# Graph network kernel: the first linear layer moved ahead of the first convolution

## The diff under test

The layer norm now writes its rows to ACC instead of the store ring. PE turns them tile by tile (ACT copies the turned tile out of PSUM between two normed tiles), multiplies by W1, and DVE copies the product to the ring XR, which SP stores to `conv1_t`; W1 is loaded behind the first chunk of X. The first convolution so sums rows that are already multiplied. When DVE closes a tile of it, it works out that tile's in-degree factor by itself, on one column (a shift and a subtraction for a first guess, then four Newton rounds of four steps), scales, adds the bias, and does ReLU times the out-degree factor. ACT issues the stores to `conv2_t` when it has made the last one-hot: six chunks, then six tiles, then the last tile. The old stage between the convolutions is gone; DVE zeroes ACC there in place of POOL, and does its 49 additions (BETB to X) after that.

```diff
@@ -23,6 +23,7 @@
 AX = mybir.AxisListType
 FAR = 1.0e6
 EPS = 1.0e-5
+HALF_EXPONENTS = 0x5F3759DF
 IN_RANGE = "computed on the chip from counts, within its range for any input"
 
 
@@ -632,13 +633,14 @@
                 sp.wait_ge(z(f"net_added{k}"), 16 * (NT // 2))
             for c in range(NCH):
                 sp.dma_start(X[:, c * CH:(c + 1) * CH, :], nodes(x2_t, c)).then_inc(z(f"x_in{c}"), 16)
-            for to, a in ((GW1, gW1), (GW2X[:, :, 0:D], gW2)):
-                sp.dma_start(to, a.rearrange("(c p) d -> p c d", p=P)).then_inc(z("tail_in"), 16)
+                if c == 0:
+                    sp.dma_start(GW1, gW1.rearrange("(c p) d -> p c d", p=P)).then_inc(z("gw1_in"), 16)
+            sp.dma_start(GW2X[:, :, 0:D], gW2.rearrange("(c p) d -> p c d", p=P)).then_inc(z("tail_in"), 16)
             for to, a in ((GB1B, gb1), (GB2X[:, 0:D], gb2), (GAMB, gamma), (BETB, beta), (FB2B, fb2)):
                 sp.dma_start(to, row1(a, D)).then_inc(z("tail_in"), 16)
             sp.dma_start(FWRB, row1(fwr.rearrange("d o -> (d o)"), D)).then_inc(z("tail_in"), 16)
             for c in range(NCH):
-                sp.wait_ge(*norms("ln3", "norm", c + 1))
+                sp.wait_ge(z("lin1"), (c + 1) * CH)
                 sp.dma_start(nodes(conv1_t, c), XR[:, c % 2, :, :]).then_inc(z(f"rows_out{c % 2}"), 16)
             def arrived(tag, k):
 
@@ -668,9 +670,6 @@
             sp.wait_ge(z("p1_mm"), NI)
             sp.dma_start(fw2a, fw2[0:HC5 * P, :].rearrange("(c p) d -> p c d", p=P)).then_inc(z("fw_in"), 16)
             sp.dma_start(fw2b, fw2[HC5 * P:H, :].rearrange("(c p) d -> p c d", p=P)).then_inc(z("fw_in"), 16)
-            for c in range(NCH):
-                sp.wait_ge(z("relu1"), (c + 1) * CH)
-                sp.dma_start(nodes(conv2_t, c), XR[:, c % 2, :, :]).then_inc(z(f"rows_out{c % 2}"), 16)
 
             for r in range(0, T - 1, 2):
                 v = table_offsets(SP_, ROW_P[:, r:r + 1], T - 2)
@@ -809,12 +808,8 @@
             pool.wait_ge(z("bsrc_set"), 1)
             gathers("p1", conv1_t)
 
-            pool.wait_ge(z("di_y"), 1)
-            for c in range(NCH):
-                pool.wait_ge(z("tile_tr"), T + (c + 1) * CH)
-                g.memset(ACCf[:, c * CH * (D + 1):(c + 1) * CH * (D + 1)], 0.0).then_inc(z("acc_zero"), 1)
-            for k in range(2):
-                pool.wait_ge(*rows_out(k, 2))
+            pool.wait_ge(z("early_out"), 16 * (NCH - 1))
+            pool.wait_ge(z("last_out"), 32)
             pool.wait_ge(z("p1_mm"), NI)
             gathers_by_rank(conv2_t)
 
@@ -931,9 +926,10 @@
                 if c < NCH:
                     ln_std("ln3", c)
                 if c >= 1:
-                    if c >= 3:
-                        act.wait_ge(*rows_out((c - 1) % 2, 1, (c - 1) // 2))
-                    ln_apply("ln3", c - 1, lambda i: X[:, (c - 1) * CH + i, :], lambda i: XR[:, (c - 1) % 2, i, :])
+                    ln_apply("ln3", c - 1, lambda i: X[:, (c - 1) * CH + i, :], lambda i: ACC[:, (c - 1) * CH + i, 0:D], 0,
+                             (lambda t: evacuate("c1", t - CH)) if c > 1 else None)
+            for t in range(T - CH, T):
+                evacuate("c1", t)
             def target_hots(tag):
 
                 def distances(i):
@@ -953,17 +949,13 @@
                     a.activation(OHP[:, i % OHR:i % OHR + 4, :], DIST[:, i % 8:i % 8 + 4, :], ACT.Relu, scale=-1.0,
                                  bias=ONES[:, 0:1]).then_inc(z("conv_oh"), 4)
             target_hots("p1")
-            inv_root("di", RM)
-            evacuate("c1", 0)
-            for t in range(T):
-                if t + 1 < T:
-                    evacuate("c1", t + 1)
-                c = t // CH
-                act.wait_ge(z("lin1"), t + 1)
-                if c >= 2 and t % CH == 0:
-                    act.wait_ge(*rows_out(c % 2, 2, c // 2))
-                a.activation(XR[:, c % 2, t % CH, :], ZB[:, t % 2, :], ACT.Relu, scale=DO[:, t:t + 1]
-                             ).then_inc(z("relu1"), 1)
+            for c in range(NCH - 1):
+                act.wait_ge(z("hidden"), (c + 1) * CH)
+                act.dma_start(nodes(conv2_t, c), ACC[:, c * CH:(c + 1) * CH, 0:D]).then_inc(z("early_out"), 16)
+            for first, end in ((T - CH, T - 1), (T - 1, T)):
+                act.wait_ge(z("hidden"), end)
+                act.dma_start(conv2_t[first * P:end * P, :].rearrange("(t p) d -> p t d", p=P), ACC[:, first:end, 0:D]
+                              ).then_inc(z("last_out"), 16)
 
 
             def transposed2(j):
@@ -1676,13 +1668,22 @@
 
             def tile_sums(tag):
 
+                v.wait_ge(z("tail_in"), 7 * 16)
                 v.memset(GC[:, :, D:D + 1], 1.0).then_inc(z("conv_one"), 1)
                 for t in range(T):
                     done = NI if t == T - 1 else v.value_load(ROW_I[:, t:t + 1], min_val=1, max_val=NI)
                     v.wait_ge(z(f"{tag}_mm"), done)
                     bank = ps[t % BANKS][:, 0:D + 1]
-                    step(v.tensor_copy(ACC[:, t, :], bank))
+                    deg, low, root = RM[:, t:t + 1], T1[:, t:t + 1], DI[:, t:t + 1]
+                    step(v.tensor_scalar(deg, bank[:, D:D + 1], 1.0, None, ALU.max))
+                    step(v.tensor_scalar(low.bitcast(I32), deg.bitcast(I32), 1, None, ALU.arith_shift_right))
+                    step(v.tensor_scalar(root.bitcast(I32), low.bitcast(I32), -1.0, float(HALF_EXPONENTS), ALU.mult, ALU.add))
+                    for _ in range(4):
+                        newton(root, low, deg, 0.0)
+                    step(v.scalar_tensor_tensor(ACC[:, t, 0:D], bank[:, 0:D], root, GB1B, ALU.mult, ALU.add))
                     v.memset(bank, 0.0).then_inc(z("bank_ready"), 1)
+                    v.tensor_scalar(ACC[:, t, 0:D], ACC[:, t, 0:D], 0.0, DO[:, t:t + 1], ALU.max, ALU.mult
+                                    ).then_inc(z("hidden"), 1)
 
             v.wait_ge(z("s_add"), NPR)
             step(v.tensor_scalar(DI, XACC[:, :, D], 1.0, None, ALU.max))
@@ -1797,6 +1798,19 @@
             v.wait_ge(z("b2_in"), 16)
             network(**MOE)
 
+            for c in range(NCH + 2):
+                if c < NCH:
+                    v.wait_ge(z(f"x_in{c}"), 16 * (2 + (c == NCH - 1)))
+                    ln_stats("ln3", c, lambda i: X[:, c * CH + i, :])
+                if 1 <= c <= NCH:
+                    ln_scale("ln3", c - 1, extra=DO)
+                if c >= 2:
+                    if c >= 4:
+                        v.wait_ge(*rows_out(c % 2, 1, (c - 2) // 2))
+                    for t in range((c - 2) * CH, (c - 1) * CH):
+                        v.wait_ge(z("tile_mm"), T + t + 1)
+                        v.tensor_copy(XR[:, c % 2, t % CH, :], ps[2 + t % 4][:, 0:D]).then_inc(z("lin1"), 1)
+            v.wait_ge(z("lin1"), T)
             v.memset(banks.rearrange("p (b n) -> p b n", n=512)[:, :, 0:D + 1], 0.0).then_inc(z("bank_ready"), BANKS)
             step(v.tensor_scalar(TILEI, ROW_D[:, 0:NI], 1.0, None, ALU.mult))
             step(v.tensor_scalar(TILEI, TILEI, (BANKS - 1) * D, None, ALU.bitwise_and))
@@ -1804,36 +1818,19 @@
             step(v.tensor_copy(CB4[:, :, 0, :], ROW_C.rearrange("p (g j) -> p g j", j=4)))
             step(v.tensor_scalar(ROW_E, ROW_D[:, 3:NI:4], 1.0 / D, 1.0, ALU.mult, ALU.add))
             v.engine_nop().then_inc(z("conv_table"), 1)
-            for c in range(NCH + 1):
-                if c < NCH:
-                    v.wait_ge(z(f"x_in{c}"), 16 * (2 + (c == NCH - 1)))
-                    ln_stats("ln3", c, lambda i: X[:, c * CH + i, :])
-                if c >= 1:
-                    ln_scale("ln3", c - 1, extra=DO)
             for k in range(2):
                 v.wait_ge(*rows_out(k, 1))
             v.engine_nop().then_inc(z("conv_ready"), 1)
             tile_sums("p1")
-            step(v.tensor_scalar(RM, ACC[:, :, D], 1.0, None, ALU.max))
-            inv_root("di", DI, RM)
-
-            v.wait_ge(z("tail_in"), 8 * 16)
-            v.wait_ge(*norms("ln3", "norm", NCH))
-
-            def product(tag, width, t, to, bias):
-                v.wait_ge(z("tile_mm"), t + 1 + TILES_BEFORE[tag])
-                return v.scalar_tensor_tensor(to, ps[2 + t % 4][:, 0:width], DI[:, t:t + 1], bias, ALU.mult, ALU.add)
+            v.engine_nop().then_inc(z("conv_ready"), 1)
+            v.wait_ge(z("early_out"), 16 * (NCH - 1))
+            step(v.memset(ACCf[:, 0:(T - CH) * (D + 1)], 0.0))
+            v.wait_ge(z("last_out"), 32)
+            step(v.memset(ACCf[:, (T - CH) * (D + 1):T * (D + 1)], 0.0))
             for t in range(T):
-                if t >= 2:
-                    v.wait_ge(z("relu1"), t - 1)
-                product("c1", D, t, ZB[:, t % 2, :], GB1B).then_inc(z("lin1"), 1)
                 if t % CH == 0:
                     v.wait_ge(z(f"x_in{t // CH}"), 16 * (2 + (t // CH == NCH - 1) + CH))
                 v.tensor_tensor(X[:, t, :], X[:, t, :], BETB, ALU.add).then_inc(z("beta_in"), 1)
```

(20 more changed lines are left out.)

## The program it belongs to

```python
def _gcn_conv(x, src, dst, W, b):
    deg_out = jnp.maximum(segment_sum(ones, src), 1.0)
    deg_in = jnp.maximum(segment_sum(ones, dst), 1.0)
    h = x * (deg_out ** (-0.5))[:, None]
    h = h @ W
    m = segment_sum(h[src], dst)
    return m * (deg_in ** (-0.5))[:, None] + b

h = _gcn_conv(layernorm(x), src, dst, W1, b1)
h = relu(h)
h = _gcn_conv(h, src, dst, W2, b2)
```

## Where the time went without the edit

| What | Measured |
|---|---|
| busy share of the span | PE 75%, POOL 59%, ACT 43%, DVE 41% |
| gathers of the first convolution | 831, 946 ns each on POOL, one in 1.25 us |
| gathers of the second convolution | 880, 952 ns each |
| PE from 3375 to 3400 us (first convolution) | 13.52 us busy of 25, granted clock 0.86 |
| PE from 3400 to 3425 us (first convolution) | 15.76 us busy of 25, granted clock 0.68 |
| PE from 3550 to 3575 us (first linear layer) | 23.65 us busy of 25, granted clock 1.00 |
| small DVE steps on seven columns, one after the other | one in 0.20 us |
| DVE addition of a 128x256 tile | 417 ns, 49 of them beside the linear layer |
| DVE memset of 128x2056 | 1.77 us |
| loads of X, issues on SP's queue, seven of 896 KB | 2437.59 to 2450.22 us |

### One profiled run, no edit

One profiled execution on the slowest core, in us unless ns is written; L12 is line 12 of the kernel. 1 busy time (PEld: TensorE's weight loads), 2 busy tenths in 40 slices (PEclk: granted clock), 3 DMA queues, 4 the chain that ended last, 5 costly groups with the idle time before them and its releaser, 6 DMA issues.

```text
span 4820.4 us, 59710 instructions
## 1 busy us (share of the span) xinstructions
PE 3627.9 (75%) x14678; PEld 2818.5 (58%) x14678; DVE 1985.9 (41%) x5928; ACT 2057.8 (43%) x4818; POOL 2862.4 (59%) x2855
## 2 busy tenths in 40 slices
PE   4666688788696899999936656656576887788885
PEld 2434466566585788888823434334354666666664
DVE  8655577777567411111130000000034554545545
ACT  7333333333254322222244444444445666666662
POOL 1777777777600133333337777777737777777770
PEclk7887899999898999999967787777788999999997
DMA  3333588788797244444453333333333333333332
GB/s 105 124 123 120 178 257 258 226 261 259 228 299 247 72 112 111 107 116 107 105 167 112 112 112 112 112 112 112 112 101 105 104 105 106 105 106 105 105 105 65
DMA packets 329269, 674.01 MB, mean 140 GB/s; under 512 B 63069, under 2 KB 142237, under 8 KB 328812
## 3 DMA queue, kind: packets, MB, share of 16 engines
q0 software_dynamic: 146768, 365.78, 26.2%
q1 hardware_dynamic: 178716, 301.28, 21.0%
q10 hardware_dynamic: 3456, 3.15, 0.2%
HBM read 512.51 MB, written 165.30 MB: 141 GB/s over the span
## 4 chain that ended last, share of the span: by engine, by line
PE 39%; POOL 28%; issue 12%; DMA 10%; DVE 7%; ACT 3%; DVEq 1%; SPq 1%; POOLq 0%; ACTq 0%
POOL work L779 16%; POOL work L789 9%; PE banks L2178 8%; PE banks L2190 8%; PE banks L2099 7%; DMA messages<-work,small 6%; PE banks L2086 5%; PE banks L2382 3%; POOL messages L739 2%; PE banks L2335 2%; DMA work<-conv_rows,tables 2%; ACT work L864 2%; PE banks L2326 2%; PE banks L2150 1%; DVEq L358 1%
## 5 line engine op out<-in xcount | busy, mean ns | idle before, releaser
L739 POOL DMA_INDIRECT messages<-work,small x880 | 911.7, 1036 | 315.2 <-issue 184.5
L789 POOL DMA_INDIRECT work<-conv_rows,tables x880 | 837.8, 952 | 274.0 <-issue 246.4
L2234 PE MATMUL banks<-work,reg_a 128*128 x1760 | 626.9, 510 | 478.4 <-issue 408.1
L779 POOL DMA_INDIRECT work<-conv_rows,tables x831 | 785.8, 946 | 308.7 <-issue 252.8
L2234 PEld LDWEIGHTS banks<-work,reg_a 128*128 128x128 f32 x1760 | 411.4, 249 | 693.9 <-issue 625.9
L864 ACT ACTIVATE work<-banks,tables 128x256 f32<-128x256 f32 x880 | 391.2, 473 | 773.5 <-PE banks L2086 526.3
L2086 PE MATMUL banks<-reg_b,reg_a 128*128 x1760 | 516.8, 437 | 236.1 <-ACT work L864 154.3
L2382 PE MATMUL banks<-work,reg_a 128*128 128x256 f32 x1760 | 517.7, 427 | 217.2 <-DMA work<-conv_rows,tables 161.7
L1907 DVE TENSOR_TENSOR reg_b<-reg_b,banks 128x256 f32 x880 | 371.3, 422 | 527.3 <-PE banks L2382 411.6
L2086 PEld LDWEIGHTS banks<-reg_b,reg_a 128*128 128x128 f32 x1760 | 345.0, 213 | 379.7 <-issue 338.4
L2382 PEld LDWEIGHTS banks<-work,reg_a 128*128 128x128 f32 x1760 | 351.0, 211 | 332.0 <-DMA work<-conv_rows,tables 211.0
(11 more groups left out here) (463 smaller groups left out, 5172.4 us busy)
## 6 DMA issues: line engine op xcount, KB each, us to landing
reg_b<-messages SPq DMA_DIRECT2D x350, 258.0 KB, 4.0
reg_a<-in_L_ffn_W_dram SPq DMA_DIRECT2D x56, 1024.0 KB, 5.1
b_rows<-messages SPq DMA_DIRECT2D x116, 258.0 KB
reg_a<-item_rows SPq DMA_DIRECT2D x110, 256.0 KB, 4.8
work<-conv_rows,tables POOLq DMA_INDIRECT x1711, 2.8
work<-messages SPq DMA_DIRECT2D x98, 258.0 KB, 3.6
messages<-work,small POOLq DMA_INDIRECT x880
conv_rows<-work SPq DMA_DIRECT2D x14, 896.0 KB, 4.1
```

What stands on the lines that cost most here:

```text
L739: g.indirect_dma_start(msgs, bass.IndirectOffsetOnAxis(ap=PIDX[:, i % 32:i % 32 + 1], axis=0), G[:, u, :], None, bounds_check=BASES[2] + L ...
L779: g.indirect_dma_start(GC[:, u, 0:D], None, table, bass.IndirectOffsetOnAxis(ap=BSRC[:, b_:b_ + 1], axis=0)).then_inc(z(f"conv_in{u // 4}" ...
L789: g.indirect_dma_start(GC2[:, u, :], None, table, bass.IndirectOffsetOnAxis(ap=source_rank(i), axis=0)).then_inc(z(f"conv_in{u // 4}"), 16)
L2234: ins = pe.matmul(banks[:, bass.ds(at, D + 1)], OHP[:, i % OHR, :], GCf[:, bass.ds(offs[i % 4], D + 1)], start=False, stop=True, skip_grou ...
```

## A guess before measuring

Bound by norming and storing rows, the first convolution's gathers, and the gap to the second's first gather, in series; +60 (linear layer ahead) +10 (clock) -57 (gap, net) is about 12 us slower: 4840 us, range 4822 to 4862.

## Timing with the edit

Change in run time: +0.26%.

The changed kernel takes 4842.78 us (median of 14 runs, 4832.03 to 4845.28) against 4828.74 us for the kernel before in the same runs: a ratio of 1.0026, with a 95% interval of 1.0018 to 1.0035, or about 13 us more (0.0026 of 4829; the two medians are 14.0 apart). The profiled execution took 4831.07 us, with a span of 4829.4 us. It is at the low end, and what stands ahead of the change was done early in it: its load of X starts at 2428.8 us, before anything that the change touches, and at 2437.6 us in the profile of before.

The account below looks back on a forecast made before the run.

Parts of the forecast that it names:

- three stretches in series: Whole kernel: norming and storing rows, POOL's first-convolution gathers, then last sum to second convolution's first gather set the time.
- Saved behind the last sum: Between last sum and second convolution's first gather: 70.5 us become about 10, which gives 60 us.
- Added ahead: Before the first convolution: PE stands about 6 us four times and 3 us once; first gather 60 us later.
- The linear tiles at 1.29 us each: Linear layer moved ahead of the first convolution: 49 tiles at the old stage's 1.29 us, 63 us.
- 10 us for the clock: Linear layer ahead of the first convolution: PE that stops and goes gets a lower clock, 10 us more.
- The early stores should be down by then.: End of first convolution: stores sent from the last one-hot on are done before the last tile's store; no cost given.
- The gathers keep their pace: POOL's first-convolution gathers: number and pace stay the same, so no time is added there.
- 3 us off for DVE's memsets and additions behind the stores: Start of second convolution: memsets and 49 additions of 0.42 us now follow the stores, taking 3 us off the gain.

## Afterwards

### Why the prediction was right

The prediction was 4840 us with a range of 4822 to 4862, slower with a chance of 0.57; 4842.8 us was measured, 0.26% slower. The main cause is that the linear layer ahead of the first convolution costs nearly what it saves behind it (60.5 us against 62.7), because the norm and the product run in lock step there, and that the six bulk stores to the second table run beside the last sums, where they slow TensorE's register loads (12.8 us).

- **What bounds the kernel here: three stretches in series around a fixed number of gathers.** Right. The gathers kept their beat of 1.25 us, and each us of the stretches was seen in the end: with 20.1 us taken from the first stretch and 12.2 us from the end of the sums, by taking the statistics ahead of the copies and spreading the stores over the convolution, the kernel was 0.33% faster than before the change instead of 0.26% slower.
- **Saved behind the last sum: 70.5 us become about 10, a gain of 60.** Right: they became 7.8 us, a gain of 62.7. The closing of the last tile took 4.8 us as forecast (4.9), its store and the first gather's issue 3.0 us, where the forecast had 4.05 us for the store and about 1 for the issue.
- **Added ahead: PE stops at four chunk borders for 6 us and at one for 3, since DVE takes the next statistics only after it has copied a chunk's products.** Right: 5.6 us four times and 2.7 us once. With the statistics taken first, all five borders took 2.7 us, and the stretch from the first statistics to the first gather went from 108.8 us (106.3 to 107.1 in four more profiles of this order) to 88.7 us.
- **The linear tiles at 1.29 us each.** Over-sized. At the full clock a tile took 1.09 us; the 1.29 came from the old stage, where PE's weight loads waited 8.8 us in 24 waits for ACT's copies of turned tiles, while ACT also did the ReLU: 0.2 us a tile over the 44 tiles. 49 tiles at 0.2 us are 10 us too much.
- **10 us for the clock.** Right in kind and size. Of the 89.9 us from PE's first product to its last, 49 tiles at 1.09 us are 53.3 and the borders 25.1; the remaining 11.5 us go to tiles that take 2.1 us after a stop. With the statistics taken first the same sum leaves 69.7 - 53.3 - 13.5 = 2.9 us. The page "TensorE: Matmul & The Clock Gate" of the Trainium skill, section on HAM oscillation, says of a matmul kernel whose TensorE waits for DMA between bursts that it is throttled again at each wait and begins the next burst at the lower clock. This trace agrees for the stops of 5.6 us: products of 2.08 us after a stop against 0.87 us once the clock is up, with a granted share of 0.53 in the 6.6 us after the first stop. After the stops of 2.7 us only the first was followed by slow tiles. The stretch ahead as a whole was forecast at 60 + 10 us more, and was 60.5.
- **"The early stores should be down by then."** This is the step that failed. They were down in time (the sixth landed at 3596.9 us, the last sum ended at 3605.5), but the prediction gave them no price. When they start, nine gathers were still to be issued and the last sums to be made, and the last sum came 19.6 us after the last gather's issue instead of 6.8. With the stores spread over the convolution it was 7.3 us and the kernel about 10 us faster; with the stores held until after the last sum, 6.3 us. What they hold up is TensorE's queue: its loads of eight table values into registers, for every four sums, took 5.05, 8.09 and 2.91 us instead of 1.92, and with the short loads between them 12.9 us more than usual, against 12.8 us that the last sum is late. The gathers landed late too, after up to 8.1 us, but TensorE's queue stood at no semaphore for over 0.06 us, so their landing is not what it waited for. It stood close behind as a second limit: 8.1 us for the last landing and 3.3 us for the last fourteen sums make 11.4 us (an estimate), against 3.5 and 3.3 before. So quick register loads alone would not have given all of the 12.8 us back; moving the stores did.
- **The gathers keep their pace.** Nearly: 831 of them took 5.1 us longer, because the wide last step of each tile's closing, a tensor_scalar from SBUF to SBUF, holds POOL up when it meets the start of a gather: the gathers together took 4.8 us more than at their median of 0.946 us. With a wide step of 0.41 us in place of that of 0.28 us the gathers took 12.0 us longer than before. The prediction had no term for it.
- **3 us off for DVE's memsets and additions behind the stores.** Measured: the second convolution from its first gather to the end took 1.9 us longer.

So the sum had +12 us (60 + 10 - 57 in rounded terms is 13) where the stages gave +17.7 in the profiles and about +13 in the times, and that it came close is in part luck, because two errors offset each other: the tiles were over-sized by 10 us, and the collision of 12.8 us was missing. Of the 4 to 5 us between stages and times some 2 us are the changed kernel's one profile, whose stretch ahead is longer than in the four others of the same order; the rest is not settled. What stands ahead of the change varied by 11 us among the profiles, and one profile for each kernel can't tell it.

### What to carry to other kernels

A stage moved off one serial gap into another must be costed with the order of the engine that serves both: where VectorE's statistics stood behind its copies, each chunk border cost 5.6 us of TensorE time and the clock after it, and one swap in the order gave back 18 to 20 us. Bulk stores that are "off the path" are not free while an engine on the path still loads registers from tables: here they cost 12.8 us at the end of the sums and nothing that the stage shows in the middle of them. Send each when it is ready, or count it. Where the profile says only "issue", look at the view of the line that loads the registers before naming a cause. A tile rate read from an old stage carries that stage's waits; take the rate from the engine's busy time (53.2 us for 49 tiles here) before multiplying.

### What the runs showed of the hardware

- A wide VectorE step from SBUF to SBUF holds up the issue of an indirect gather on GpSimd if it has begun by 0.17 us after the gather's start (0.20 us with two inputs) and still runs at 0.14 us; the gather ends 0.81 us after the step: 0.95 us became up to 1.26 us beside a tensor_scalar of 0.28 us, and up to 1.42 us beside a scalar_tensor_tensor of 0.41 us with both inputs in SBUF. 128x1 steps alone had no such effect on any of 298 gathers.
- The hold goes the other way too, with one of the two kinds of step: a tensor_scalar that began 0.52 to 0.75 us after the gather's start lasted 0.32 to 0.54 us instead of 0.28 and ended 0.10 to 0.12 us after the gather (7 times in the changed kernel, 21 times without the Newton rounds). The scalar_tensor_tensor took 0.41 us wherever it began.
- The page "SBUF — State Buffer" of the Trainium skill, section "Who interferes with whom", says that VectorE and GpSimd share one pair of SBUF ports under an exclusive lock, taken by VectorE's two-port modes and, against GpSimd's reads, by steps with two SBUF inputs. The trace agrees in that both kinds of step lengthen gathers, with the numbers above, though no run here shows the ports or the mode themselves; it adds that only a short moment of the gather is open to it.
- Bulk stores of 258 GB/s (341 GB/s with the gathers) stretched the time from issue to landing of gathers of the same core from a median of 2.8 us to up to 8.1 us.
- Beside the same stores a load of eight table values into registers in TensorE's queue took up to 8.09 us, against 1.92 to 1.95 us in 204 loads of the changed kernel without them, and a load of one value up to 1.16 us against 0.29. With the stores spread over the convolution six loads took 2.8 to 4.1 us, each beside one store; with the stores after the last sum, none beside the sums took over 1.95 us.
